# Moving two of a slot's products behind f in a two-layer adapter kernel

## The edit

In slots 6 to 15 the second piece of the slot's `main`, two products, is issued behind `ffn_and_x1` and ahead of `hidden(n + 1)`. It stood ahead of `h_and_z`. The orders of the other engines are the same as before.

```diff
@@ -1301,10 +1301,10 @@
                     main(t, 3, 2)
                 h_transpose(n - 4)
                 h_to_z(n - 5)
-                main(t, at + 5, 2)
                 h_and_z(n - 3)
                 cond(n)
                 ffn_and_x1(n - 1, n - 2)
+                main(t, at + 5, 2)
                 if n + 1 < NT:
                     hidden(n + 1)
```

## The computation

```python
# layer 0, per row of x
h   = gelu(einsum('bct,bch->bht', x, W_sess[ids]) + b_sess[ids])    # session product
c   = (einsum('bht,hs->bst', h, W2) + b2) * tmask
f   = einsum('bsi,io->bso', c.astype(f16), W_int4) + bias
x1  = x + f
# layer 1
y   = einsum('bsd,od->bso', x1, base_weight) + base_bias
y  += einsum('bsr,bor->bso', einsum('bsd,brd->bsr', x1, A[ids]), Bw[ids])   # low-rank products
H   = einsum('btd,od->bto', y, W) + b
z   = einsum('btd,dr->btr', y, A_z)
# router weights from H[:, 1::2, :8] and z, scaled by maxima over everything
out = x1 + H + einsum('btr,ro->bto', z * p_mix, Bmat) * scaling
```

## The kernel as it stood

| what | value |
|---|---|
| median of 3 runs | 178.49 us (177.92 to 179.19) |
| the profiled execution | 179.19 us, its span 177.4 us |
| TensorE matmuls busy | 169.4 us, 95% of the span |
| VectorE busy | 129.9 us, 73% |
| ScalarE busy | 81.2 us, 46% |
| products with G's rows | 192, 52.4 us, 406 ns each, 0.0 us idle before them |
| TensorE's share of the chain that ended last | 84% |

### Its profile

How to read it: one execution, slowest core, us unless ns; L and a number is a source line. 1 busy time by engine, 2 the same in 40 slices (tenths; PEclk the granted TensorE clock), 3 DMA queues, 4 the chain that set the end, 5 groups by cost and what they waited for, 6 DMA issues and landing times.

```text
span 177.4 us, 3951 instructions
## 1 busy us (share of the span) xinstructions
PE 169.4 (95%) x1269; PEld 117.7 (66%) x1269; DVE 129.9 (73%) x318; ACT 81.2 (46%) x181; POOL 70.3 (40%) x96
## 2 busy tenths in 40 slices
PE   6889999999999997999999999999999999999993
PEld 2757763666665764666675677666779868778881
DVE  4999989975586683687987878867564578866941
ACT  0481385736875543755676566756232401022000
POOL 7557923004335607566653861043042822420000
PEclk9999999999999999999999999999999999999999
DMA  3989950299659423778263366144213364663983
GB/s 103 291 270 240 250 192 7 83 292 292 239 134 349 167 82 79 230 213 248 67 181 83 81 195 180 47 83 154 57 30 127 88 191 153 194 217 115 380 339 115
DMA packets 25678, 30.34 MB, mean 171 GB/s; under 512 B 7467, under 2 KB 16811, under 8 KB 25659
## 3 DMA queue, kind: packets, MB, share of 16 engines
q1 hardware_dynamic: 21392, 18.81, 34.5%
q0 software_dynamic: 3648, 11.08, 20.5%
q10 hardware_dynamic: 618, 0.22, 0.5%
HBM read 19.34 MB, written 6.55 MB: 146 GB/s over the span
## 4 chain that ended last, share of the span: by engine, by line
PE 84%; DVE 6%; issue 3%; DMA 3%; POOL 2%; ACT 1%; DVEq 0%; POOLq 0%; ACTq 0%
PE ps_all L1240 24%; PE ps_all L1189 8%; PE ps_all L1071 7%; PE ps_all L1101 7%; PE ps_all L1154 6%; PE ps_all L1166 5%; PE ps_all L1214 4%; PE ps_all L1244 4%; PE ps_all L1193 4%; PE ps_all L1212 3%; DMA WT<-L_dram,idx_l 3%; PE ps_all L1380 2%; PE ps_all L1082 2%; DVE pid_f L639 1%; PE ps_all L1227 1%
## 5 line engine op out<-in xcount | busy, mean ns | idle before, releaser
L1240 PE MATMUL ps_all<-G,xT_all 128*128 128x512 f32 x192 | 52.4, 406 | 0.0
L1240 PEld LDWEIGHTS ps_all<-G,xT_all 128*128 128x128 f32 x192 | 34.1, 189 | 10.6 <-issue 4.7
L341 POOL DMA_INDIRECT wsel<-in_L_cond_W_sess,idx_w x16 | 16.8, 1052 | 44.7 <-PE ps_all L1154 40.4
L491 ACT ACTIVATE gel<-ps_all,bsess 128x256 f32<-128x256 f32 x64 | 25.2, 485 | 7.0 <-PE ps_all L1154 6.8
L620 DVE TENSOR_TENSOR xT_all<-ps_all,xT_all 128x512 fp32r<-128x512 f32 (+2 forms) x37 | 18.8, 509 | 11.4 <-ACT xT_all L423 10.4
L353 POOL DMA_INDIRECT lz<-L_z_dram,idx_l x16 | 16.0, 1002 | 23.5 <-PE ps_all L1227 22.0
L423 ACT ACTIVATE xT_all<-ps_all 128x512 fp32r<-128x512 f32 (+1 forms) x36 | 16.3, 456 | 14.3 <-PE ps_all L1227 8.6
L1189 PE MATMUL ps_all<-W,cT 128*128 128x512 f16 x64 | 21.2, 382 | 0.1
L362 POOL DMA_INDIRECT WT<-L_dram,idx_l x16 | 15.7, 984 | 13.7 <-PE ps_all L1244 10.1
L620 DVE TENSOR_TENSOR x_all<-x_all,ps_all 128x512 f32<-128x512 f32 (+1 forms) x24 | 14.8, 661 | 7.5 <-PE ps_all L1380 6.0
L1193 PE MATMUL ps_all<-ident,x_all 128*128 128x128 f32 x64 | 16.5, 273 | 0.1
(11 more groups left out here) (186 smaller groups left out, 278.9 us busy)
## 6 DMA issues: line engine op xcount, KB each, us to landing
out<-x_all SPq DMA_DIRECT2D x15, 256.0 KB, 2.4
x_all<-in_x SPq DMA_DIRECT2D x3, 1024.0 KB, 8.3
az<-AT SPq DMA_DIRECT2D x44, 64.0 KB, 2.3
Wbs<-AT SPq DMA_DIRECT2D x20, 64.0 KB
x_all<-in_L_ffn_W SPq DMA_DIRECT2D x2, 512.0 KB, 4.4
x_all<-in_L_cond_base_weight SPq DMA_DIRECT2D x4, 256.0 KB, 7.0
x_all<-in_L_cond_lora_B_w SPq DMA_DIRECT2D x4, 256.0 KB, 6.5
x_all<-in_x SPq DMA_DIRECT2D x2, 512.0 KB, 8.7
```

Of the source, the lines that this page charges most:

```text
L341: nc.gpsimd.indirect_dma_start(wsel[:, u, :], None, W_sess.rearrange("s c h -> (s c) h"), bass.IndirectOffsetOnAxis(idx_w[:, t:t + 1], 0)) ...
L491: nc.scalar.activation(gel[:, j, :], ps[j][:, 0:TH], ACT.Gelu, bias=bsess[:, BT * t + j:BT * t + j + 1]).then_inc(s_gelu, 1)
L1240: mm(dst, xT_all[:, t, a * KC + j, :], G[:, c, j, :], start=i == 0, stop=False, skip_group_check=True)
```

## On the chip

The kernel now needs 6.4% more time.

The kernel after the change took 189.85 us in the median of 3 executions (189.80 to 194.47), against 178.49 us (177.92 to 179.19) before. The ratio is 1.0641, with a 95% interval of 1.0567 to 1.0715: slower by 6.4%. The profiled execution took 189.80 us, its span is 188.1 us; before they were 179.19 us and 177.4 us, so the two traces differ by 10.7 us.

What follows compares the result with a forecast made beforehand. The prediction took TensorE to bound the slot loop without idle time; 7.0 us at session products, 1.8 us in slot 15 and 1.0 us of small delays summed to 9.8 us, giving 188.3 us, range 184.5 to 191.5 us.

Steps and rivals of the forecast that it cites:

- Direction and place: Slot loop: move saves nothing, even slots harmless, odd slots delay TensorE through VectorE's order; slower by over 1%, chance 0.96.
- Four waits at the session product: Slots 7, 9, 11 and 13: session product 1.75 us late each time because VectorE's add starts later; 7.0 us.
- The stretch from the add to `zsum`: VectorE in odd slots, from the start of the add to the end of sum_hz: 1.64 us.
- The hand-over between the engines: Between VectorE and TensorE at the session product: about 0.1 us, part of the 1.75 us per wait.
- The wait in slot 15, the last of the loop: Last ffn_and_x1 waits for x1 of tile 14: 4.65 us less 11 products of 2.77 us, about 1.8 us.
- The small waits: After the four late session products: VectorE late with x_lo, plus constant_rows_of_Bstk in slots 7 and 9; 1.0 us together.
- The other side: Loop and tail: add ends soon enough or tail waits absorb delays, leaving 178.5 us; chance within 1% 0.03.

## Looking back

### Why the prediction was right

**The main cause.** The kernel became 6.4% slower because VectorE works in a fixed order, and in every odd slot (one round of the loop; a tile's products take two) that order begins with the add of a tile's finished bank. Moving the tile's last two products behind f kept VectorE from starting that add (3.27 us idle in slot 11), and `hT_lo`, `add_z` and `sum_hz` behind it, three short operations on which the next session product of TensorE waits. TensorE had no listed idle time in this stretch before; after, it waits 1.93 us at the session product four times, 2.07 us at the last f, and twice 0.2 us: 10.2 us of a span that grew by 10.7 us. Putting VectorE's add behind the transpose of c, with TensorE's order left as the change has it, brought the kernel from 189.85 us to 181.54 us and removed all of these waits; that shows it. The Trainium skill, page "DVE: scalar operands, raw-bit mode, write accounting and state across instructions", section "5. Flops that outlive an instruction", says that VectorE's queue is one in-order queue; the trace agrees, the four operations start one after the other once the add's wait ends (106.15, 106.87, 107.20, 107.51 us).

**Direction and place: right.** The prediction said that TensorE bounds the loop without idle time, that the move saves nothing there, that even slots are harmless and odd slots stall the next session product through VectorE's order. With only the pairs of the even slots moved (they do not end a tile) the kernel took 180.17 us, ratio 1.0109 (1.0033 to 1.0185). So about five sixths of the loss belong to the odd slots, and at least seven tenths by the interval. The rest was forecast as zero. The execution at full granted clock took 178.30 us, against a median of 178.19 us for the kernel before beside it, and the three at a mean clock of 0.98 to 0.99 took 180.0 to 181.2 us. Whether moving these pairs makes the lower clock more frequent is not shown.

**Four waits at the session product: forecast 7.0 us, measured 7.7 us.** The stretch from the add to `zsum` was right (1.64 us forecast, 1.65 us measured). The hand-over between the engines was put at 0.1 us, for which no row was given; the trace shows 0.03 us from the last product to the add and 0.25 us from the end of `zsum` to the session product.

**The wait in slot 15, the last of the loop: forecast 1.8 us, measured 2.07 us.** The forecast was VectorE's stretch from the add to x1, 4.65 us, less the 2.77 us of the 11 products that TensorE does meanwhile. That is 1.88 us, and about 2.0 us with the hand-over, which this term left out. With slot 15's pair alone put back, this wait vanished and the ratio fell from 1.0641 to 1.0530, 2.0 us, with intervals that overlap. That the number came close is partly luck. VectorE's stretch took only 4.29 us, as operations with no wait between them overlap a little more; but TensorE had only 2.48 us of work left after the add's start (133.33 to 135.81 us), and f started 0.26 us after x1: 4.29 - 2.48 + 0.26 = 2.07 us.

**The small waits: forecast 1.0 us, measured 0.35 us.** They were to come from VectorE being late with `x_lo`, which the next low-rank products need, and from the pieces of the constant rows. VectorE comes late with `x_lo` only once in the list of waits, by 0.20 us behind slot 9, where it has such a piece; 0.15 us stand at the last transposes of x1. Gaps too short for the list add about 0.3 us between 94.06 and 108.05 us, a stretch that took 13.99 us, where the same work took 11.57 us before the change and the listed waits are 2.13 us. The term was an estimate, and it was too high.

**What the sum did not have.** Two terms nearly cancel in the pair of traces. In the trace after, the granted clock falls behind the first of the new waits, and the two slots from 78.87 to 94.06 us take 15.19 us, against 13.57 us for the same work and the same wait from 108.05 to 121.62 us: 1.6 us. (Against the same two slots in the trace without slot 15's pair, 13.85 us at full clock, it is 1.3 us.) Against that, 1.25 us of idle time in slots 6 and 7 before the change (1.06 us ahead of the low-rank products, 0.19 us for the DMA of the adapter rows) are not there after. 10.2 + 1.6 - 1.25 = 10.5 us of the 10.7 us. This accounts for the two traces, not for every execution: another one of the changed kernel, at a mean granted clock of 1.00, took 189.85 us all the same, and what it spent the 1.6 us on is not known. The forecast of 188.3 us was 1.6 us low, inside its range of 184.5 to 191.5 us.

**The other side.** The prediction's strongest way to no loss was that the add ends soon enough, or that the tail has waits to take the delay in. Neither holds: with the products only one step earlier, between cond and f, the session product still waited 0.62 us each time and the kernel took 185.04 us; and in the tail the 2.07 us came through in full.

### What to carry to other kernels

On the engine that bounds the kernel, where an instruction stands decides also when another engine may go on, and an engine with a fixed order holds back everything behind the operation that waits. Before moving an instruction that ends an accumulation, find who waits for it, what stands behind that operation in its engine's order, and who needs that soonest; here 1.65 us of such work stood between the moved products and the next instruction of TensorE. If the products must stand late, move the consumer back as well, behind what others need sooner; here that won back 8.3 of 11.4 us.

### What the runs showed of the hardware

The granted clock of TensorE can fall from 1.00 (2.4 GHz) to 0.50 (1.2 GHz) behind an idle time of less than 2 us, in an otherwise full stretch. The view of stretches of the kernel after, columns: stretch, length, busy time and count of PE, PEld, DVE, ACT, POOL, then the granted clock, DMA share and GB/s (the clock is 0.50 from 80 to 82 us, which the second row averages with the full clock ahead of it):

```profile
76.00:78.87 2.87, 0.94 (x7) 0.46 (x4) 1.70 (x6) 1.08 (x2) 1.68 (x2) 1.00 0.73 163
78.87:82.00 3.13, 3.13 (x23) 2.13 (x23) 3.03 (x8) 1.57 (x4) 1.53 (x2) 0.60 0.97 327
82.00:84.00 2.00, 2.00 (x28) 1.73 (x26) 0.70 (x3) 0.49 (x2) 1.45 (x2) 0.77 0.45 128
84.00:90.00 6.00, 6.00 (x74) 3.88 (x58) 4.12 (x9) 3.96 (x10) 2.05 (x3) 1.00 0.23 67
```

Ahead of the fall TensorE had been idle for 1.93 us; five products of G's rows then took 2.50 us instead of 1.43. With the products moved and VectorE's add placed later the clock was 0.59 from 69 to 72 us behind an idle time of 1.63 us, with only slot 6's pair moved 0.57 from 74 to 78 us behind 1.72 us. The Trainium skill, page "TensorE: Matmul & The Clock Gate", section "What's actually happening", says that a gate between the 2.4 GHz source and the array lets only part of the pulses through, by how busy the array has been recently. The falls here agree with it as far as each came behind an idle time. An idle time is not enough by itself: the other three waits of 1.93 us in the same trace were followed by no fall, and neither were the four of 1.93 to 1.94 us in the trace without slot 15's pair. No run here isolated what decides it.

The same program can come out at either clock. With only slot 6's pair moved, seven executions at a mean granted clock of 0.998 or more took 177.82 to 178.78 us and seven at 0.979 to 0.990 took 180.25 to 181.39 us. A difference of 1% between two medians of a few executions of this kernel can come from that alone.
